# Attention blocks of up to 512 keys: one inversion of a row sum per head instead of one per two heads

**Trace summary.** One profiled execution on the slowest core, in us unless ns is written; L12 is line 12 of the kernel. 1 busy time (PEld: TensorE's weight loads), 2 busy tenths in 40 slices (PEclk: granted clock), 3 DMA queues, 4 the chain that ended last, 5 costly groups with the idle time before them and its releaser, 6 DMA issues.

```text
span 1124.7 us, 15416 instructions
## 1 busy us (share of the span) xinstructions
PE 1074.8 (96%) x5076; PEld 818.9 (73%) x5076; DVE 869.3 (77%) x1756; ACT 580.6 (52%) x1091; POOL 334.7 (30%) x287
## 2 busy tenths in 40 slices
PE   5899999899999999999999999999999888999998
PEld 3688767777887777778877777887776546777786
DVE  6578868884888688758867885788588668888876
ACT  3256646563766466556646664666466432223212
POOL 2453115411341154134114411341120014444421
PEclk9899999999999999999999999999999899999999
DMA  7238754774667457727773775476446842333131
GB/s 256 75 72 163 143 106 89 155 145 94 121 125 140 103 116 158 149 57 154 124 145 75 160 140 113 95 135 134 98 85 119 174 124 66 77 71 84 33 102 76
DMA packets 396457, 130.79 MB, mean 116 GB/s; under 512 B 332924, under 2 KB 385660, under 8 KB 396380
## 3 DMA queue, kind: packets, MB, share of 16 engines
q1 hardware_dynamic: 393692, 124.98, 53.6%
q10 hardware_dynamic: 2688, 4.84, 1.2%
HBM read 52.17 MB, written 2.10 MB: 48 GB/s over the span
## 4 chain that ended last, share of the span: by engine, by line
PE 66%; DVE 20%; issue 5%; ACT 5%; DMA 3%; SPq 1%; POOL 0%; DVEq 0%; ACTq 0%
PE ps L1293 12%; PE ps L1295 12%; PE ps L1294 12%; PE ps L1399 4%; PE ps L1401 4%; PE ps L1400 4%; DVE p L1081 4%; PE ps L1412 4%; PE ps L1413 4%; PE ps L1414 4%; ACT p L760 2%; DVE znib L1204 2%; DVE rows L1060 2%; DMA pt_even<-p 2%; PE ps L1520 2%
## 5 line engine op out<-in xcount | busy, mean ns | idle before, releaser
L1081 DVE SCALAR_TENSOR_TENSOR p<-rows,inv_up,p 128x128 f16<-128x128 f32 (+7 forms) x256 | 240.3, 960 | 62.8 <-ACT p L760 59.8
L747 ACT ACTIVATE rows<-rows,low 128x128 f32<-128x128 f32 (+7 forms) x256 | 196.2, 767 | 134.8 <-DVE low L1060 134.1
L760 ACT ACTIVATE p<-rows,inv_up 128x128 f16<-128x128 f32 (+7 forms) x256 | 191.3, 771 | 103.5 <-DVE inv_up L1074 98.3
L1060 DVE CUSTOM_DVE_ANT_0 rows<-ps,sdist,consts 128x128 f32<-128x128 f32 (+7 forms) x256 | 198.9, 812 | 13.3 <-PE ps L1295 12.7
L587 POOL TENSOR_SCALAR w_hi<-w_raw 128x512 fp32r<-128x512 f32 x72 | 52.1, 724 | 525.7 <-DMA w_raw<-w_qkv_dram 525.7
L1293 PE MATMUL ps<-k_hi,q_hi 128*128 128x512 f32 (+4 forms) x384 | 143.8, 375 | 14.1 <-DVE low L1060 11.2
L1293 PE MATMUL ps<-h_hi,w_hi 128*128 128x512 f32 x320 | 129.3, 404 | 5.0 <-DVE h_lo L951 5.0
L1295 PE MATMUL ps<-k_hi,q_lo 128*128 128x512 f32 (+4 forms) x384 | 133.0, 346 | 0.0
L1294 PE MATMUL ps<-k_lo,q_hi 128*128 128x512 f32 (+4 forms) x384 | 132.9, 346 | 0.0
L1294 PE MATMUL ps<-h_lo,w_hi 128*128 128x512 f32 x320 | 127.2, 398 | 0.0
L1295 PE MATMUL ps<-h_hi,w_lo 128*128 128x512 f32 x320 | 127.2, 397 | 0.0
(11 more groups left out here) (141 smaller groups left out, 2149.4 us busy)
## 6 DMA issues: line engine op xcount, KB each, us to landing
w_raw<-w_qkv_dram SPq DMA_DIRECT2D x72, 256.0 KB, 3.4
wo_raw<-w_o_dram SPq DMA_DIRECT2D x8, 1024.0 KB, 6.1
wmod<-w_mod_dram ACTq DMA_DIRECT2D x4, 1024.0 KB, 8.6
q<-gate_q_dram SPq DMA_DIRECT2D x40, 64.0 KB, 2.4
q<-up_q_dram SPq DMA_DIRECT2D x40, 64.0 KB, 3.6
qd<-down_q_dram SPq DMA_DIRECT2D x10, 256.0 KB, 3.3
x<-x_dram SPq DMA_DIRECT2D x8, 256.0 KB, 3.8
wv_raw<-w_qkv_dram SPq DMA_DIRECT2D x8, 256.0 KB, 3.8
```

Source lines behind the costliest of these rows:

```text
L747: nc.scalar.activation(e, e, ACT.Exp, scale=-1.0, bias=low[:, i % 2, g:g + 1], accum_out=rowsum[:, i % 2, g:g + 1]).then_inc(exp_done, 1)
L760: nc.scalar.activation(pair_of(h, 0, w), row_of(h, w), ACT.Copy, scale=inv_up[:, i % 2, g:g + 1]).then_inc(p_hi_done, 1)
L1060: dve.tensor_tensor_reduce(out=halves(row_of(h, w), nb), in0=ps[:, bank:bank + nb, 0:wb], in1=halves(sdist[:, S - w:S], nb), scale=consts[ ...
L1081: dve.scalar_tensor_tensor(out=pair_of(h, w, 2 * w), in0=row_of(h, w), scalar=inv_up[:, i % 2, g:g + 1], in1=pair_of(h, 0, w), op0=ALU.mul ...
```

**Starting point.**

| what | value |
| --- | --- |
| three runs | 1120.91, 1123.8, 1128.72 us |
| the profiled execution, its own time | 1126.63 us |
| its span | 1124.7 us |
| TensorE busy | 1074.8 us (96%) |
| VectorE busy | 869.3 us (77%) |
| ScalarE busy | 580.6 us (52%) |
| GpSimd busy | 334.7 us (30%) |
| mean granted clock of TensorE | 0.985 of full speed |
| chain that ended last | TensorE 66%, VectorE 20%, ScalarE 5% |

**Computes.**

```python
q = qkv[..., :NH * D].reshape(B, S, NKV, G, D)      # NH, NKV, D = 32, 8, 128; G = 4
...
scores = jnp.einsum('bqhgd,bkhd->bhgqk', q, k) * scale
...
bias = -slopes[:, :, None, None] * sqrt_dist
bias = jnp.where(rel[None, None] >= 0, bias, -jnp.inf)
attn = jax.nn.softmax(scores + bias[None], axis=-1)
out = jnp.einsum('bhgqk,bkhd->bqhgd', attn, v).reshape(B, S, NH * D)
return out @ w_o
```

**Patch.**

`invert` now does one head at a time in all blocks, and the helpers that counted inversions by twos are gone. In `few_keys` VectorE inverts head 0 already after the third bias step, and the others each one step ahead of where their weights are needed; ScalarE puts the high half of heads 0 and 1 between the later exponentials; the projection's parts move one head later on both engines. Arithmetic on each element is unchanged. `many_keys` keeps its order.

```diff
--- before.py
+++ after.py
@@ -122,20 +122,6 @@
 def last_scores(h):
 
     return max(b for b in range(h - 2 * G, h) if set(score_banks(b)) & set(score_banks(h)))
-
-
-def per_inverse(n):
-
-    return 2 if n % NT < NT // 2 else 1
-
-
-INVERSES = sum(G // per_inverse(n) for n in range(UNITS))
-
-
-def inverses(h):
-
-    n, g = h // G % UNITS, h % G
-    return sum(G // per_inverse(b) for b in range(n)) + g // per_inverse(n) + 1 + INVERSES * (h // HEADS)
 
 
 def group_index(kind, hd, n, half):
@@ -751,7 +737,7 @@
 
                 h, i = n * G + g, n % NT
                 w = (i + 1) * P
-                act.wait_ge(inv_ready, it * INVERSES + inverses(h))
+                act.wait_ge(inv_ready, it * HEADS + (h + 1))
 
                 for b in last_users(h):
                     j, total, count = turn_of(b)
@@ -777,13 +763,13 @@
 
                 exponential(it, n, 0)
                 exponential(it, n, 1)
+                weights_hi(it, n, 0)
                 exponential(it, n, 2)
+                weights_hi(it, n, 1)
                 exponential(it, n, 3)
-                weights_hi(it, n, 0)
-                weights_hi(it, n, 1)
+                weights_hi(it, n, 2)
                 if between:
                     project_hi(it, *between)
-                weights_hi(it, n, 2)
                 weights_hi(it, n, 3)
 
             def many_keys(it, n, between):
@@ -1067,10 +1053,10 @@
             def invert(it, n, g):
 
                 h, i = n * G + g, n % NT
-                heads = slice(g, g + per_inverse(n))
-                dve.wait_ge(exp_done, it * HEADS + (h + per_inverse(n)))
+                heads = slice(g, g + 1)
+                dve.wait_ge(exp_done, it * HEADS + (h + 1))
                 dve.reciprocal(inv[:, i % 2, heads], rowsum[:, i % 2, heads]).then_inc(inv_raised, 1)
-                dve.wait_ge(inv_raised, it * INVERSES + inverses(h))
+                dve.wait_ge(inv_raised, it * HEADS + (h + 1))
                 dve.tensor_scalar(inv_up[:, i % 2, heads], inv[:, i % 2, heads], P_SCALE, None, ALU.mult
                                   ).then_inc(inv_ready, 1)
 
@@ -1101,14 +1087,16 @@
                 if after_two:
                     after_two()
                 bias_and_minimum(it, n, 2)
+                invert(it, n, 0)
                 bias_and_minimum(it, n, 3)
-                invert(it, n, 0)
+                invert(it, n, 1)
                 weights_lo(it, n, 0)
+                invert(it, n, 2)
                 weights_lo(it, n, 1)
-                invert(it, n, 2)
+                invert(it, n, 3)
+                weights_lo(it, n, 2)
                 if between:
                     project_lo(it, *between)
-                weights_lo(it, n, 2)
                 weights_lo(it, n, 3)
 
             def many_keys(it, n, after_two, between):
```

**Outcome.** The kernel now needs 1.3% less time.

The changed kernel takes 1109.7 us (median of 4 runs, 1107.96 to 1112.52) against 1125.1 us before: a ratio of 0.9867, with a 95% interval of 0.9824 to 0.991. It is faster by about 15 us. Its profiled execution took 1112.52 us, with a span of 1110.6 us against 1124.7, so the two traces differ by 14.1 us.

A forecast was written before the change was run, and what follows sets the result against it. TensorE was taken to bound the attention, busy for 96% of the span, with 18.9 us of waits for VectorE; about a quarter back, some 5 us, gave 1119 us, range 1111 to 1127 us.

The forecast's parts named there:

- the hold-up by GpSimd: Softmax multiplications on VectorE: wide form (mean 451 ns) held up while GpSimd works, narrow not; units beside it about a microsecond shorter.
- the inversions' work: VectorE's reciprocals and multiplications: 1.22 us becomes 1.26 us in each of 32 units, about 1 us more over the kernel.
- the new orders: ScalarE starts high halves earlier and turned weights land sooner, for which TensorE does not wait; no gain priced.
- a quarter of the waits: TensorE's waits for VectorE's bias step and output's low half: about a quarter of 18.9 us back, some 5 us.
- the recorded waits as a ceiling: TensorE's waits for VectorE, 11.2 us bias step and 7.7 us low half: at most 18.9 us, less than 2%, returns.
- VectorE's lag: Around the step from 512 to 640 keys VectorE is behind, busy 4.97 of 5 us, and TensorE falls to 4.23.
- The other side: Added VectorE instructions hold score and projection banks longer: TensorE loses 0.3 us in 32 units, 10 us: 1134 us.

**Why the prediction was wrong.**

The prediction was 1119 us, in a range of 1111 to 1127, and faster by over 1% at a chance of 0.15. The kernel takes 1109.7 us.

**The main cause.** TensorE bounds the attention, but in the blocks of 256 to 512 keys of each pair's second key head VectorE, which takes its instructions in order, fell behind it (12.08 us on average for the block of 384 keys before, 10.23 after). TensorE then waited when VectorE came to its blocks of 512 to 768 keys: 8.5 us in the first three pairs of key heads before, none after. The change shortens VectorE's way there by two things of about equal worth. The multiplication on two columns, held up by GpSimd, goes: with this alone split into single columns, the kernel before took 1116.9 us against 1125.0, 8 us. And ScalarE and VectorE take a new order over inversions of one head at a time: with one inversion per head but both engines in the old order the kernel took 1117.1 us, so the new orders are worth the other 7 us (with the projection's move, which was never run alone). With the whole change in the second key head's blocks alone it took 1110.5 us, so the first key head's blocks give nothing that can be measured.

**Right: the hold-up by GpSimd.** The prediction took the 451 ns of the wide multiplication to be a mean over a form that GpSimd holds up, and the narrow form not to be. The trace of before shows 0.17 us without a GpSimd instruction beside it and 0.92 us with one, and after the change every multiplication takes 0.15 us. It put the saving at about a microsecond in a unit beside a busy GpSimd: splitting the multiplication alone took the second key head's block of 384 keys from 12.08 to 10.79 us. It held the inversions' work to grow by about 1 us: reciprocals and multiplications together went from 79.3 to 80.1 us.

**Failed: the new orders, priced at nothing.** The prediction saw that ScalarE would start its high halves earlier, and dismissed it because TensorE does not wait for the turned weights; of VectorE's new order it counted only what it pushes back. TensorE does not wait for the turned weights, in either trace. But VectorE waits for the high half before each low half, and VectorE is in order: while it stands there, it makes neither the bias step that frees a bank for scores nor the output's low half, and those two are what TensorE waits for. The idle time before the low halves was in the trace of before, 59.8 us in 96 waits; it fell to 33.2 with both orders, and the time from 1117.1 to 1109.7 us. The worth of both orders is shown; that all of it comes through this idle time is not. With ScalarE's new order alone the kernel took 1117.0 us and the idle time was 66.3, but with VectorE's alone it took 1113.6 us, and the idle time was 58.5, as with neither.

**Mis-sized: a quarter of the waits.** TensorE's waits for VectorE's bias step and for the output's low half were 18.9 us, and the prediction took back a quarter of them, some 5 us, for the wide multiplication. The multiplication alone gave 8 us. With the whole change the waits fell by 8.1 us, or 43%: all of the 8.5 us in the first three pairs, and nothing of the last pair's 10.4. From run to run the waits and the time go roughly together: 25.1 us of waits at 1130.6 us, 18.9 at 1125.1, 14.9 at 1117.1, 12.3 at 1113.6, 12.4 at 1110.5, 10.8 at 1109.7.

**Failed: the recorded waits as a ceiling.** It called these 18.9 us the most that could come back, and expected the gain to show as fewer waits. In the first three pairs the change gained 11.8 us, where only 8.5 us of waits were recorded. Of the 14.1 us between the traces, 5.8 are less busy time of the same matmuls. In one stretch at the full clock, 1.15 us that had been counted as busy went away with the waits. Another part is the clock, from the windows of the kernel before (busy us by engine, clock, DMA share, GB/s):

```profile
215.00:220.00 5.00, 2.61 (x10) 2.35 (x9) 4.47 (x10) 2.01 (x4) 3.36 (x3) 0.78 0.51 113
220.00:225.00 5.00, 5.00 (x23) 4.00 (x22) 4.36 (x10) 4.15 (x8) 1.96 (x2) 0.88 0.43 84
```

and of the changed kernel:

```profile
215.00:220.00 5.00, 5.00 (x26) 3.50 (x25) 4.15 (x10) 4.16 (x8) 1.92 (x2) 1.00 0.54 117
220.00:225.00 5.00, 5.00 (x25) 3.81 (x24) 4.50 (x10) 2.75 (x5) 0.00 (x0) 1.00 0.77 145
```

TensorE was idle for 2.39 of 5 us, and its clock then fell to half, 1.2 GHz instead of 2.4, for a part of these two rows; without the wait it kept the full clock. Clocks of 0.78 and 0.88 over 5 us each cost at most 1.7 us here. From 60 us on, TensorE was busy at half the clock for 16.9 us in the trace of before, in five places, and for 6.8 in that of the changed kernel, in two. Half of the difference, 5.0 us, is the most that this can have cost, an estimate from these times; so the clock can be most of the 5.8 us. How much of it the change brought, and how much differs from one execution to the next, is open: the mean granted clock was 0.989 over the 33 runs of the kernel before, 0.992 over the four of the changed one, and 0.988 over the ten of the slowest experiment, at 1130.6 us. That is 0.001 less than before, too little to explain the 5.6 us that it lost.

**Misplaced.** The prediction put VectorE's lag at the step from 512 to 640 keys. TensorE's waits do end about there, but VectorE loses the time before: the rows that it read, 605 to 620 us, are the block of 384 keys and the start of that of 512.

**The other side did not come.** Score and projection banks held longer by VectorE's added instructions were to cost 0.3 us in each of 32 units, 1134 us. Two more reciprocals per unit cost nothing that can be measured (1117.1 us with them, 1116.9 without). A loss came from a combination that the change does not have: ScalarE's new order over inversions still made by twos and late took 1130.6 us.

**What to carry to other kernels.**

On an engine that runs in order, price the idle time in front of each instruction as well as its busy time: what it delays can be the next thing that the bound engine needs, however unrelated. When two in-order engines hand work back and forth, try both orders together: here one engine's order alone gave at best part of the gain (1113.6 us against 1109.7 with both) and at worst a loss. And a tiny instruction whose mean is three times that of its narrower form (451 against 154 ns) deserves to be split by what the other engines do beside it, before it is merged to save an instruction.

**What was not expected of the hardware.**

A multiplication on two columns cost up to 1.17 us beside GpSimd, seven times its 0.17 us alone, so that two single ones at 0.15 us each were cheaper than one double. The low halves of the weights take longer beside GpSimd too: in the trace of before, those of 384 keys took 0.61 us without a GpSimd instruction beside them (14 of 32) and 1.39 on average with one (18 of 32). In the changed kernel 31 of the 32 meet GpSimd, and their mean rose from 1052 to 1176 ns. VectorE's busy time did not fall, because 10.0 us more of reciprocals and the longer low halves took back the 9.2 us that the multiplications gave.
